# A two-layer tail of attention, masked network, linear attention and experts: the tail's attention turned, its counts and key sums spread

## The chip, the cores and the metric

One core of one Trainium2 chip runs the whole program. The metric is device time in microseconds, the median over repeated executions. TensorE (PE) multiplies matrices into PSUM, which has eight banks of 512 fp32 columns on 128 partitions. VectorE (DVE), ScalarE (ACT) and GpSimd (POOL) work on SBUF; the first two also read PSUM. SyncE (SP) issues most transfers. Each engine runs its own list in order and waits on semaphores.

## The reference, cut to what matters

Four blocks run over x of 1024 tokens and 128 features, with 6404 context rows. Each adds its result to x, and each takes a normalised x (mean and variance over the features).

```python
x = x + softmax(LN(x) @ ctx.T) @ ctx                      # first attention
# masked network, up to three steps; a step with k = 512 of 1536 features active
h = relu(LN(x) @ Wm.T * active);  x_new = h @ Wp.T
ck = relu(mean_over_tokens(x_new) @ Wc1.T) @ Wc2.T        # 1536 logits
new_mask = top 512 of softmax(ck);  done when under 70% of it is new
# linear attention: 16 heads of 8 features, keys and values from ctx
qh, kh, vh = heads(LN(y @ wq)), heads(LN(ctx @ wk)), heads(LN(ctx @ wv))
q1, k1 = relu(qh) + 1e-6, (relu(kh) + 1e-6) * mask
kv = einsum('bhnd,bhne->bhde', k1, vh * mask)             # per head 8 x 8
att = (q1 @ kv) / (q1 @ sum_n k1 + 1e-6)                  # then [heads, tokens, 8] is
x = x + LN(att.reshape(tokens, 128) @ dense_w + dense_b)  # read as [tokens, 128]
# experts: sigmoid gate, top 4 of 16, gated silu units of 64 features and a shared one
x = x + shared(LN(x)) + sum_e weight_e * expert_e(LN(x))
```

The `reshape` reads the 16 heads' results, laid out head by head, as rows of 128: sixteen successive tokens of one head make one row of the dense layer's input.

## The kernel before, in words

Features lie on the partitions and tokens on the columns, in two halves j of 512 tokens (`half(j)`). A first pass takes row maxima and projects the context to keys and values; a second pass takes the exponentials and their weighted sums. Both passes fill the span to about 223 us, and the change leaves them as they are. Products that need full precision are written as three fp32r products of high and low parts; others are fp32, which the trace shows as two passes for each product.

Behind them comes the tail, whose order on each engine is written out by hand. `layer_norm(k, j)` on VectorE (lines 842 to 871) is the second half of every normalisation: TensorE centres (`centre`, a product with a centring matrix) and later averages the squares (`variance`); ScalarE squares, then takes a logarithm and an exponential for the inverse root and squares that (`ln_squares`, `ln_root`, `ln_root_square`, lines 558 to 582); VectorE scales, forms the error of the root and refines. k is 1 for the network's input, 2 to 4 for the linear attention (input, query, output), 5 for the experts. PSUM banks are given by `LN_BANKS`, and each normalisation keeps its squares and roots in a scratch area of `ln_scratch`.

The tail's steps, with the lines that matter:

- The first attention ends in four VectorE steps for each half (lines 941 to 944): the inverse of the sum is refined once, the numerator multiplied, and x updated. VectorE also clamps the keys (`relu_k`, line 933) in two parts.
- `add_kv(part)` (line 1340) sums keys times values over the 51 context tiles into bank 3, in parts cut by `KV_CUTS`; they fill gaps of TensorE. Tiles 24 to 43 and 44 to 50 stand behind the network's products.
- The network's one step raises and lowers (`raise_tile`, `lower_tile`) with three banks in turn. Then come the mean over tokens, the first layer (32 values), the second layer (`second_layer`, 1536 logits in three banks), and the copies of the logits to SBUF (`copy_logits`).
- `sum_heads` (lines 1017 to 1030) turns the key sums into a block matrix `kv_b` for the numerators and one for the denominators, `k_den`, both 128 x 128.
- The attention has features on partitions: `attend` makes denominators and numerators for 512 tokens each, ScalarE takes the inverse (`att_inverse`), VectorE refines it and multiplies (`attended`), `turn` turns pieces of 32 columns, ScalarE and VectorE copy them, and `group` turns them again so that the reshaped rows stand on the columns. ScalarE copies them to `att`, and `dense` multiplies.
- Whether the network goes on is decided by counting. For each of 12 tiles of 128 logits VectorE compares 512 logits with the tile's own (`in_front_of_first`, lines 985 and 986), with a tie rule; TensorE sums the comparisons with a matrix of ones (13 products into bank 3, lines 1477 and 1480); VectorE counts and writes `go_on` (lines 1084 and 1085, the verdict). Every engine branches on it. With this data the network stops, and the branch called onward is run.
- Onward, x gets the base (x, network output and beta, line 1091), the fourth normalisation and the sum (line 1096). The fifth follows, the gate (line 1498, on ScalarE line 792, top 4 of 16 on VectorE lines 1108 to 1121) and the experts: `in_products` and `sum_up` for 18 pairs of unit and half, with the shares' rows broadcast by transfers through DRAM and multiplied in by GpSimd (line 533). Two transfers of a half each write x out.

`keep_busy(bank, n)` issues n products of no use between others.

## Time and profile before

| | us |
|---|---|
| median of 3 runs (358.88 to 360.24) | 360.0 |
| the profiled execution's own time | 360.56 |
| its span in the trace | 358.7 |
| TensorE, VectorE, ScalarE, GpSimd busy | 340.8, 271.3, 238.0, 121.1 |
| first and second pass | up to about 223 |
| tail | from there |

The busy times are sums over the whole span, so a high share says little of one stretch. The tail has to be read by its own stretches and its own timeline. A granted clock of 1.00 is TensorE's upper level, 0.50 its lower one. A row with x2 holds two instructions; its duration runs from the first start to the last end.

### The profile page before, as it was taken

The page shows a single profiled execution, that of the slowest core. Times are in us where ns is not written, and L with a number is a line of the kernel's source. Part 1 is how long each engine was busy: PE and PEld are TensorE (multiplying, and loading weights), DVE is VectorE, ACT ScalarE, POOL GpSimd, SP SyncE. Part 2 cuts the span into 40 slices and gives each one's busy share as a digit, 9 for nine tenths or more (in the row PEclk, how much of TensorE's full clock was granted, in tenths as well). Part 3 has the DMA queues.
Part 4 walks back from the last instruction along what each step waited for, and adds up shares of the span by engine and source line. Part 5 has one row for each costly group of instructions (what it writes and reads, how often), then busy time and mean ns, then how long its engine had stood idle before and what let it go on. Part 6 is the DMA issues. An engine that isn't in the chain of part 4 may idle for free.

```text
span 358.7 us, 5330 instructions
## 1 busy us (share of the span) xinstructions
PE 340.8 (95%) x1461; PEld 246.3 (69%) x1461; DVE 271.3 (76%) x456; ACT 238.0 (66%) x575; POOL 121.1 (34%) x112
## 2 busy tenths in 40 slices
PE   8999999999999999999999999999997998999994
PEld 5778778756888888888888887644732763767661
DVE  3999999987888988888888899950374886864232
ACT  3998898988878778877878776464346526733220
POOL 5523122217437347296665290000000000006850
PEclk9999999999999999999999999999976989999999
DMA  4121121750303305305113000000000002009901
GB/s 135 37 76 37 37 73 37 251 188 35 110 0 110 110 0 175 104 5 175 70 40 110 9 6 3 0 0 1 2 0 0 2 0 66 1 24 232 221 2 64
DMA packets 10603, 22.83 MB, mean 64 GB/s; under 512 B 2084, under 2 KB 3240, under 8 KB 10584
## 3 DMA queue, kind: packets, MB, share of 16 engines
q1 hardware_dynamic: 10144, 22.44, 20.9%
q10 hardware_dynamic: 440, 0.16, 0.2%
q8 instruction: 8, 0.13, 0.2%
q14 instruction: 11, 0.09, 0.1%
HBM read 15.32 MB, written 0.59 MB: 44 GB/s over the span
## 4 chain that ended last, share of the span: by engine, by line
PE 80%; ACT 10%; DVE 6%; issue 2%; POOL 1%; ACTq 0%; DVEq 0%; POOLq 0%
PE ps L1185 11%; PE ps L1309 7%; PE ps L1310 7%; PE ps L1304 7%; PE ps L1302 6%; PE ps L1303 6%; PE ps L1311 6%; PE ps L1523 4%; PE ps L1237 4%; PE ps L1226 4%; ACT junk L638 4%; PE ps L1340 3%; PE ps L1366 2%; PE ps L1504 2%; PE ps L1502 2%
## 5 line engine op out<-in xcount | busy, mean ns | idle before, releaser
L919 DVE TENSOR_TENSOR e_lo<-ps,e_hi 128x512 fp32r<-128x512 f32 (+1 forms) x102 | 70.0, 686 | 17.2 <-ACT ps L692 17.1
L691 ACT ACTIVATE e_hi<-ps 128x512 fp32r<-128x512 f32 (+1 forms) x102 | 60.6, 595 | 28.8 <-PE ps L1304 28.2
L922 DVE TENSOR_TENSOR e_sum<-ps,e_sum 128x512 f32<-128x512 f32 (+1 forms) x102 | 69.4, 681 | 0.0
L898 DVE TENSOR_REDUCE pmax<-ps 128x1 f32<-128x640 f32 (+1 forms) x80 | 61.9, 822 | 2.0 <-PE ps L1237 1.6
L692 ACT ACTIVATE ps<-ps 128x512 f32<-128x512 f32 (+1 forms) x102 | 60.7, 595 | 0.0
L533 POOL TENSOR_TENSOR e<-z 128x512 f32<-128x512 f32 x15 | 19.0, 1290 | 114.8 <-DMA z<-share_rows 110.7
L1237 PE MATMUL ps<-c_hi,y_hi 128*128 (+2 forms) x160 | 48.9, 387 | 3.8 <-ACT c_hi L611 2.3
L1304 PE MATMUL ps<-y_hi,w_lo 128*128 128x512 f32 x102 | 40.7, 399 | 0.0
L1302 PE MATMUL ps<-y_hi,w_hi 128*128 128x512 f32 x102 | 40.4, 396 | 0.0
L1303 PE MATMUL ps<-y_lo,w_hi 128*128 128x512 f32 x102 | 40.2, 394 | 0.0
L1309 PE MATMUL ps<-e_hi,cn_hi 128*128 128x512 f32 x100 | 39.7, 397 | 0.3 <-DVE e_lo L919 0.2
L1310 PE MATMUL ps<-e_lo,cn_hi 128*128 128x512 f32 x100 | 39.7, 397 | 0.0
L1311 PE MATMUL ps<-e_hi,cn_lo 128*128 128x512 f32 x100 | 38.8, 388 | 0.0
L1237 PEld LDWEIGHTS ps<-c_hi,y_hi 128*128 128x128 f32 x160 | 27.4, 188 | 15.4 <-DVE pmax L898 5.8
L504 POOL TENSOR_TENSOR cn_lo<-c_in,cn_hi 128x640 fp32r<-128x640 f32 x10 | 15.8, 1576 | 62.3 <-ACT cn_hi L698 62.3
L638 ACT ACTIVATE junk<-z 128x128 f32 (+1 forms) x102 | 30.2, 300 | 2.0
L1226 PE MATMUL ps<-w_kv,c_in 128*128 128x256 f32 x102 | 30.8, 383 | 0.0
L473 POOL TENSOR_TENSOR c_lo<-e,c_hi 128x640 f32 (+1 forms) x11 | 16.0, 1458 | 40.5 <-ACT e L616 40.5
L1130 DVE TENSOR_TENSOR z<-ps,c_in 128x512 f32<-128x512 f32 x16 | 11.0, 691 | 21.5 <-PE ps L1504 17.3
L799 ACT ACTIVATE c_in<-ps 128x512 f32<-128x512 f32 x18 | 10.6, 596 | 21.8 <-PE ps L1504 21.8
L1302 PEld LDWEIGHTS ps<-y_hi,w_hi 128*128 128x128 f32 x102 | 19.1, 188 | 5.1 <-issue 0.5
L1309 PEld LDWEIGHTS ps<-e_hi,cn_hi 128*128 128x128 f32 x100 | 18.7, 187 | 5.7 <-DVE e_lo L919 1.2
(231 smaller groups left out, 632.2 us busy)
## 6 DMA issues: line engine op xcount, KB each, us to landing
z<-share_rows SPq DMA_DIRECT2D x16, 256.0 KB, 7.7
c_in<-in_ctxT SPq DMA_DIRECT2D x10, 320.0 KB, 2.9
w_hi<-c_hi SPq DMA_DIRECT2D x10, 320.0 KB, 2.5
w_lo<-c_lo SPq DMA_DIRECT2D x10, 320.0 KB, 3.0
c_in<-in_ctx SPq DMA_DIRECT2D x10, 320.0 KB, 3.4
wm<-in_wmT SPq DMA_DIRECT2D x1, 768.0 KB, 5.0
wp<-in_wpT SPq DMA_DIRECT2D x1, 768.0 KB, 6.1
e<-in_e_win SPq DMA_DIRECT2D x1, 576.0 KB, 3.8
```

The source lines that it names most:

```text
L691: a.activation(e_hi[rows, buf, half(j)], bank, ACT.Exp)
L692: a.activation(bank, bank, ACT.Exp).then_inc(e_ready, 1)
L898: v.tensor_reduce(pmax[:, group, m:m + 1], ps[:, bank:bank + 2, 0:width], AX_XY, ALU.max)\
L919: v.tensor_tensor(e_lo[rows, buf, half(j)], bank, e_hi[rows, buf, half(j)].bitcast(F32), ALU.subtract).then_inc(p_ready, 1)
L922: v.tensor_tensor(e_sum[rows, half(j)], bank, e_sum[rows, half(j)], ALU.add)\
L1237: ins = mm(ps[:, bank + b, 0:width], w, c_hi[:, bass.ds(col, width)], start=True, stop=True)
L1302: mm(out, hi, y_hi[:, half(j)], start=True, stop=False)
L1303: mm(out, hi, y_lo[:, half(j)], start=False, stop=False)
L1304: mm(out, lo, y_hi[:, half(j)], start=False, stop=True).then_inc(s_ready, 1)
L1309: mm(out, hi, e_hi[rows, buf, half(j)], start=False, stop=False)
L1310: mm(out, hi, e_lo[rows, buf, half(j)], start=False, stop=False)
L1311: mm(out, lo, e_hi[rows, buf, half(j)], start=False, stop=stop).then_inc(p_free, 1)
```

## The change: what it does

- Start: `w_dense` is loaded in four parts, with its rows in another order (depth before head), behind ScalarE's table load; its mean is subtracted in steps of its own.
- First attention: VectorE makes `x_base` = inverse times numerator in three steps instead of four. TensorE adds the centred old x and the centred `x_base` in one PSUM group (`centre_first`, `centre_on`). GpSimd adds `x_base` into x, and clamps the later 27 key tiles. The same split is used for the second half of normalisation 2; the network's sum, with x and with beta, is made on GpSimd.
- Key sums: parts of 8, 6, 2, 8, 8, 6 and 13 tiles, between the products of normalisations 1 to 3; the second layer's three banks no longer stand together.
- Attention: the weights of each product are 64 tokens of q at a stride of 16, and the result has tokens on partitions. `k_den` is 128 x 16. Denominators lie on 64 x 256 of bank 3, numerators on four banks of 64 x 512. VectorE multiplies with the inverse as it copies out of PSUM; `group` turns 16 times. The second turning and its copies go.
- q: one clamping step with a constant `beta_eps` instead of two steps; the factor gamma moves into the normalisation's scaling.
- Counts: VectorE makes 8 of 12 comparisons, GpSimd 4 and the tie's product. The counting products stand behind the dense product and its first variance.
- Verdict: the first half of normalisation 4 stands ahead of it and the second half right behind, both before the branch. Normalisation 5 is centred from the base and from y with a scaled centring matrix `center_g`, summed in one PSUM group. The 14 `keep_busy` products ahead of the verdict go.
- Experts: the split of y into high and low parts is made on GpSimd, the gate in halves, the first two units' products ordered by which part of y they need. The last half of x is added and written out in two quarters. The output weights' load waits for the first x of the sum instead of the base.

```diff
-KV_CUTS = (0, 15, 18, 21, 24, 30, 36, 44, TILES)
-KV_FIRST = KV_CUTS[4]
+KV_CUTS = (0, 8, 14, 16, 24, 32, 38, TILES)
+KV_FIRST = 24
+NUM_BANKS = (4, 5, 6, 7)
+DEN_BANK = 3
+POOL_FIRST = 8
...
@@ gpsimd
+            pool.wait_ge(kv_tiles, GROUPS + 1)
+            g.tensor_scalar(z[:, KV_FIRST:TILES, 0:P], z[:, KV_FIRST:TILES, 0:P], 0.0, EPS6, ALU.max, ALU.add)\
+             .then_inc(kv_relu_rest, 1)
+            for j in range(NH):
+                pool.wait_ge(x_read, j + 1)
+                pool.wait_ge(w_set, j + 1)
+                g.tensor_tensor(x[:, half(j)], x[:, half(j)], x_base[:, half(j)], ALU.add).then_inc(x_moved, 1)
...
+            pool.wait_ge(row_capped, 1)
+            for f in range(POOL_FIRST, FT):
+                g.tensor_scalar(in_front[f], ck_row[:, 0:TOPK], ck_col[:, f:f + 1], None, ALU.is_lt).then_inc(front_pool, 1)
+            pool.wait_ge(tied, 1)
...
+            for j in range(NH):
+                pool.wait_ge(y5_high, j + 1)
+                g.tensor_tensor(y_lo[:, half(j)], y[:, half(j)], y_hi[:, half(j)].bitcast(F32), ALU.subtract)\
+                 .then_inc(y5_split, 1)
@@ scalar
+            rows = HEADS // len(NUM_BANKS)
+            for c in range(len(NUM_BANKS)):
+                part = slice(c * rows * DEPTH, (c + 1) * rows * DEPTH)
+                act.dma_start(w_dense[part, :], t["dense_w"][part, :].rearrange("(n d) m -> d n m", n=rows)).then_inc(dense_in, 16)
...
+            def attention(way, link):
+                act.wait_ge(way["den_set"], 1)
+                link(a.activation(att_den, ps[0:NB, DEN_BANK, 0:HEADS * HEADS], ACT.Ln, bias=eps6[0:NB, :]))
+                a.activation(att_den, att_den, ACT.Exp, scale=-1.0).then_inc(way["att_inv"], 1)
+                for j in range(NH):
+                    act.wait_ge(way["grouped"], j + 1)
+                    a.activation(att[:, half(j)], ps[:, j, :], ACT.Copy).then_inc(way["att_in"], 1)
@@ vector
-                link(v.tensor_tensor(w, ps[:, 4 + j, :], r, ALU.mult))
-                v.scalar_tensor_tensor(x[:, half(j)], w, -1.0 / P, x[:, half(j)], ALU.mult, ALU.add).then_inc(x_next, 1)
+                v.scalar_tensor_tensor(x_base[:, half(j)], ps[:, 4 + j, :], -1.0 / P, r, ALU.mult, ALU.mult).then_inc(w_set, 1)
...
+            queries(0, first, link)
+            sum_heads()
+            bank_maximum(0, 0, link)
+            queries(1, first, link)
+            bank_maximum(0, 1, link)
+            bank_maximum(0, 2, link)
+            logits_max(link)
+            own_logits(0, link)
...
+            attended(first, link)
+            for f in range(POOL_FIRST):
                 in_front_of_first(f, link)
+            layer_norm(4, 0)
             dve.wait_ge(ranks_ready, 1)
             ...
+            layer_norm(4, 1)
             dve.wait_ge(verdict, 1)
@@ tensor
+            def attend(way):
+                keep_busy(DEN_BANK, 3)
+                pe.wait_ge(way["q_set"], NH)
                 pe.wait_ge(kv_heads, 2)
+                by_row = q[:].rearrange("p (b n) -> p n b", n=HEADS)
                 for n in range(HEADS):
+                    ins = mm(ps[0:NB, DEN_BANK, n * HEADS:(n + 1) * HEADS], by_row[:, n, :], k_den[:], start=True, stop=True)
+                ins.then_inc(way["den_set"], 1)
+                keep_busy(0, 2)
+                rows = HEADS // len(NUM_BANKS)
+                for c, bank in enumerate(NUM_BANKS):
+                    by_depth = ps[0:NB, bank, :].rearrange("p (d n h) -> p n d h", n=rows, h=HEADS)
+                    for n in range(rows):
+                        ins = mm(by_depth[:, n], by_row[:, c * rows + n, :], kv_b[:].rearrange("p (d h) -> p d h", h=HEADS),
+                                 start=True, stop=True)
+                    ins.then_inc(way["num_set"], 1)
+                    if c % 2 == 1:
+                        keep_busy(0, c + 1)
...
+            second_layer(1)
+            second_layer(2)
+            pe.wait_ge(kv_heads, 2)
+            keep_busy(DEN_BANK, 3)
             logit_columns(0)
+            attend(first)
+            group(first)
+            dense(first)
+            variance(4, 0)
+            for f in range(POOL_FIRST):
                 pe.wait_ge(front_set, f + 1)
+                mm(ps[:, 3, :], ones_r[:], in_front[f], start=(f == 0), stop=False)
...
+            variance(4, 1)
             pe.wait_ge(verdict, 1)
...
+            for j in range(NH):
+                pe.wait_ge(x_based, j + 1)
+                mm(ps[:, LN_BANKS[5][j][0], :], center[:], x_base[:, half(j)], start=True, stop=False)
+            for j in range(NH):
+                pe.wait_ge(ln_out, NH * 4 + j + 1)
+                centre_on(5, j, center_g, y)
                 variance(5, j)
...
+            keep_busy(5, 4)
+            gate_products(0)
+            keep_busy(5, 4)
```

## Rows read from the trace of the kernel before

**Rows 1.** The page: its head and its chain of waits, by engine.
```profile
span 358.7 us, 5330 instructions
...
PE 80%; ACT 10%; DVE 6%; issue 2%; POOL 1%; ACTq 0%; DVEq 0%; POOLq 0%
```
**Rows 2.** Stretches: from:to, length, each engine's busy time (instructions), granted clock, DMA share, GB/s.
```profile
265.10:275.30 10.20, 9.51 (x11) 2.68 (x9) 5.22 (x9) 3.85 (x7) 0.00 (x0) 0.50 0.00 0
...
284.50:289.00 4.50, 4.50 (x36) 4.08 (x35) 4.21 (x12) 1.93 (x4) 0.00 (x0) 1.00 0.01 4
289.00:292.50 3.50, 3.50 (x9) 2.53 (x9) 3.50 (x10) 0.00 (x0) 0.00 (x0) 0.51 0.00 0
...
300.50:311.00 10.50, 9.01 (x37) 5.34 (x37) 7.85 (x12) 6.01 (x10) 0.00 (x0) 1.00 0.00 1
...
316.20:353.40 37.20, 37.15 (x134) 24.27 (x134) 13.54 (x20) 10.41 (x18) 18.98 (x15) 1.00 0.51 116
```
**Rows 3.** Timeline 226 to 238 us: start, duration, engine, line, instruction [idle before].
```profile
226.27 3.51 PE L1340 MATMUL ps<-z 128*128 128x130 f32 x30
...
228.04 0.69 DVE L944 SCALAR_TENSOR_TENSOR x<-e,x 128x512 f32<-128x512 f32 x1
...
229.62 1.02 PE L1185 MATMUL ps<-x,center 128*128 128x512 f32 x2
...
232.49 0.69 ACT L575 ACTIVATE e<-ps,eps 128x512 f32<-128x512 f32 x1 [1.22 <-PE ps L1185]
...
233.87 0.69 DVE L854 SCALAR_TENSOR_TENSOR y<-ps,e 128x512 f32<-128x512 f32 x1 [0.42 <-ACT e L576]
...
234.95 0.75 DVE L860 SCALAR_TENSOR_TENSOR e<-ps,eps,e 128x512 f32<-128x512 f32 x1 [0.39 <-ACT e L581]
...
236.58 1.96 PE L1185 MATMUL ps<-y,wm 128*128 128x512 f32 x4 [0.41 <-DVE y L865]
```
**Rows 4.** Timeline 261 to 277 us: key sums, second layer, second query product, its variance, q.
```profile
261.66 0.16 DVE L1021 COPY kv_s<-ps 128x2 f32<-128x2 f32 x1 [6.32 <-PE ps L1340]
...
263.37 3.78 PE L1185 MATMUL ps<-wc,r_b 32*128 32x512 f32 x6 [0.88 <-DVE r_b L963]
...
267.07 2.08 PE L1185 MATMUL ps<-y,w_q 128*128 128x512 f32 x2
...
269.84 2.07 PE L1185 MATMUL ps<-z,mean_w 128*128 128x512 f32 x2 [0.69 <-ACT z L569]
...
276.17 0.43 DVE L1037 TENSOR_SCALAR c_in<-c_in 128x512 f32<-128x512 f32 x1
```
**Rows 5.** Timeline of short TensorE instructions: logit columns, regroupings, gate.
```profile
281.04 0.90 PE L1396 MATMUL ps<-ident,e 1*128 1x1 f32 x12
...
284.51 3.71 PE L1420 MATMUL ps<-ident,z 32*128 32x32 f32 x32
...
310.26 0.99 PE L1498 MATMUL ps<-gate_w,y 128*128 128x16 f32 x8
```
**Rows 6.** Timeline 289 to 302 us: comparisons, first step behind the verdict, centring.
```profile
289.37 1.66 DVE L986 TENSOR_SCALAR e_lo<-e,ck_col 128x512 fp32r<-128x512 f32 x4
...
294.87 1.41 DVE L1091 SCALAR_TENSOR_TENSOR x<-x,beta_c,e_sum 128x512 f32<-128x512 f32 x2 [0.73 <-DVE go_on L1085]
...
300.50 1.12 PE L1185 MATMUL ps<-x,center 128*128 128x512 f32 x2 [0.40 <-DVE x L1096]
```
**Rows 7.** GpSimd's groups by shape: busy us, mean ns of one, idle before.
```profile
L533 POOL TENSOR_TENSOR e<-z 128x512 f32<-128x512 f32 x15 | 19.0, 1290 | 114.8 <-DMA z<-share_rows 110.7 <-PE ps L1523 4.0
...
L478 POOL TENSOR_TENSOR y_lo<-y,y_hi 128x512 fp32r<-128x512 f32 x2 | 3.0, 1520 | 6.3 <-ACT y_hi L668 6.3
L512 POOL CAST c_hi<-e 128x1152 fp32r<-128x1152 f32 x2 | 2.3, 1148 | 0.0
```
**Rows 8.** Timeline at 13 us: VectorE's refinement while GpSimd subtracts from 13.10.
```profile
13.04 0.69 DVE L865 SCALAR_TENSOR_TENSOR y<-z,y 128x512 f32<-128x512 f32 x1
```
**Rows 9.** Timeline at 9 us: VectorE's first scaling, behind w_dense's mean.
```profile
9.29 0.75 DVE L854 SCALAR_TENSOR_TENSOR y<-ps,y_scale,z 128x512 f32<-128x512 f32 x1 [1.07 <-ACT z L576]
```

More of the change, by code:

```diff
@@ L425, in _ @@
                 sp.dma_start(share[at:at + EH, u, :], share_rows[n:n + 1, :].to_broadcast([EH, L])).then_inc(share_in[u], 16)
-            for j in range(NH):
-                sp.wait_ge(fin_set, j + 1)
-                sp.dma_start(t["out"][:, half(j)], x[:, half(j)]).then_inc(out_done, 16)
-            sp.wait_ge(out_done, 16 * NH)
+            for n, cols in enumerate((half(0), quarter(0), quarter(1))):
+                sp.wait_ge(fin_set, n + 1)
+                sp.dma_start(t["out"][:, cols], x[:, cols]).then_inc(out_done, 16)
+            sp.wait_ge(out_done, 16 * 3)
         @block.gpsimd
@@ L809, in _ @@
             further_step(1)
-            copy_logits(1)
+            for b in range(FULL // HALF):
+                copy_logits(1, b)
             act.wait_ge(verdict, 2)
@@ L818, in _ @@
                     ln_root_square(k, j, again)
-            for j in range(NH):
-                att_inverse(j, again, link_on)
-            regroup(again, link_on)
+            attention(again, link_on)
             act.br("act_onward")
@@ L1149, in _ @@
             spread_r1(1)
-            logits_max(1, link_on)
+            for b in range(FULL // HALF):
+                bank_maximum(1, b, link_on)
+            logits_max(link_on)
             own_logits(1, link_on)
@@ L1270, in _ @@
                 differ(0, part, 16, 1)
[L1271 removed]
+            pe.wait_ge(centred, 3)
             project(1, 0, 1, 0, 1, True)
@@ L1342, in add_kv, with centre_on, centre_first @@
                     ins.then_inc(kv_sum, 1)
+            def centre_on(k, j, weights, source, way=first):
+                mm(ps[:, LN_BANKS[k][j][0], :], weights[:], source[:, half(j)], start=False, stop=True).then_inc(way["ln"][0], 1)
+            def centre_first(k, j):
+                mm(ps[:, LN_BANKS[k][j][0], :], center[:], x[:, half(j)], start=True, stop=False).then_inc(x_read, 1)
+            centre_first(1, 0)
             pe.wait_ge(kv_relu, 1)
             add_kv(0)
-            for j in range(NH):
-                pe.wait_ge(x_next, j + 1)
-                centre(1, j, x)
-                add_kv(1 + j)
-                variance(1, j)
-            add_kv(3)
+            pe.wait_ge(w_set, 1)
+            centre_on(1, 0, center, x_base)
+            centre_first(1, 1)
+            variance(1, 0)
+            pe.wait_ge(w_set, 2)
+            centre_on(1, 1, center, x_base)
+            add_kv(1)
+            variance(1, 1)
+            pe.wait_ge(x_moved, NH)
+            centre_first(2, 1)
+            add_kv(2)
             pe.wait_ge(late_in, 16 * N_LATE)
@@ L1426, in dense @@
                 for j in range(NH):
+                    pe.wait_ge(way["att_in"], j + 1)
                     one(ps[:, LN_BANKS[4][j][0], :], w_dense[:], att[:, half(j)], way["ln"][0])
-                for j in range(NH):
-                    variance(4, j, way)
+            pe.wait_ge(centred, 4)
             pe.wait_ge(ln_out, NH + 1)
@@ L1547, in _ @@
             nc.switch_bb("pe_further", parent=fork)
+            pe.wait_ge(ln_out, 5 * NH)
             further_step(1)
             first_layer(1)
-            second_layer(1)
+            pe.wait_ge(r1_set, 2)
+            for b in range(FULL // HALF):
+                second_layer(b)
             logit_columns(1)
```

365 lines of the change are left out of this document (173 added, 192 removed).

## The prediction

> **What bounds the kernel now.** I read the chain of waits on the page first: 80% of it is TensorE, 10% ScalarE, 6% VectorE [rows 1]. Then the table by stages from 223 us on, since nothing but two loads at the start changes before [rows 2], and in it the stretches where TensorE waits or the granted clock is at its lower level. The reader is to see three kinds. From 316.2 us TensorE is busy 37.15 of 37.20 us, at the full clock: nothing of the change can shorten that by much. From 265.1 to 275.3 and from 289.0 to 292.5 the granted clock is at its lower level, 1.2 GHz (0.50, 0.51), with TensorE on the path. In between VectorE and ScalarE hand halves of 512 tokens to and fro. Last came the timelines of these stretches [rows 3 to 6], since what is worth something depends on which instruction is late there, and for what.
>
> All times below are on the profile's clock; where I write "now" it is the old kernel. The profiled execution took 360.56 us (span 358.7, 1.86 around it), 0.56 above the median of 360.0. I sum against 360.56 and take 0.56 off at the end.
>
> **Step 1, end of the first attention, first normalisation.** Now the query is centred at 229.62, because 30 instructions of 15 key tiles (3.51 us, so 0.234 a tile) stand ahead on TensorE, though x would be there at about 228.75 [rows 3]. Afterwards the old x is centred ahead (a product of 512 fp32 columns is two passes of 0.43, 0.86 of issue and 0.16 until the result), then 8 tiles (1.87): from 226.2 to 228.9. VectorE's three steps instead of four are done at 228.0, when now the fourth begins [rows 3]. So the centring ends 0.7 earlier. Its normalisation goes on as now (root at 232.49, scaling at 233.87, first use at 236.58), but TensorE's list has grown: variance, centring, 6 tiles, variance (which waits for a square until about 233.7), centring, 2 tiles end at 235.95. First use 235.95, gain 0.65. The new wait of TensorE for GpSimd's addition into x, with all later TensorE work queued behind it, is free: 1.29 us for a half [rows 7], begun at 230.2, done at 231.5, wanted at 234.6. Ahead of it on GpSimd's queue stands the clamping of 27 key tiles, 3456 columns; by the cast's 1.0 ns a column [rows 7] that is 3.5 us, and GpSimd has nothing else to do until then. The two-layer network behind is unchanged: 18 products of 0.86 back to back.
>
> **Step 2, key sums spread out.** Now VectorE waits 6.32 us for the key sums [rows 4], the second layer's six passes start at 263.37 and take 3.78 instead of 2.6, the second query product takes 2.08, its variance 2.07, and the second half of q is ready at 276.60 [rows 4]. Afterwards TensorE issues from 251.7: 8 tiles (253.6), centring (254.45), query product 0, bias and first layer (255.7), variance (256.6), 8 tiles (258.5), variance (259.3), 6 tiles (260.7), query product 1 (the value it wants is ready at 260.4; 261.6), one logit bank (262.5), 13 tiles (265.5), variance (266.4). ScalarE's root then starts at 266.55; root and exponential take 1.38 until the scaling, the three VectorE steps 0.72 + 0.78 + 0.72 [rows 3], one clamping instead of two 0.55 with its gap: 4.15. q is ready at 270.7, 5.9 earlier than now, 5.25 of it won here. Some 3.3 of that is the clock: 1.2 on the logits, 1.05 each on query product and variance. The key sums themselves come later (265.7 against 261.66), but only the denominator waits for them, and they are spread by 267.1.
>
> **Step 3, attention with tokens on partitions.** It replaces four wide products, four reciprocal passes, 64 turnings and six wide copies by 16 + 16 products with 64 weight columns, each two passes: 64 short instructions. No row has this shape. Nearest are the 8 gate passes (16 moving columns, 0.99, so 0.12 each) and the 32 regroupings (3.71, 0.116 each); the 12 single columns (0.90, 0.07) bound it below. I take 0.117; the bounds on 64 are -3.0 and +0.45 [rows 5]. The schedule: the logit columns wait for ScalarE's copies (269.7) and end at 270.6, three cover products 271.3, denominators 275.05, two cover products 275.5, numerators with two more 279.7. The inverse has only 256 columns; two ScalarE and two VectorE steps at 0.45 to 0.5 are done at 277.15, hidden. VectorE's last piece takes 0.78 (0.75 for a step of 512 columns with a PSUM input [rows 3]): 280.7. Sixteen turnings 1.87, dense products 1.72, a variance 0.86: 285.3. VectorE has 8 of 12 comparisons done at 284.4, behind the pieces: four take 1.66 [rows 6], four that are cut in two about 0.5 each. GpSimd starts its four at 273.0, with a product behind: at 0.58 each (a cast of 1152 columns takes 1.148) or at 1.29 (its two-operand price) it ends at 276.7 to 279.5 [rows 7], and is wanted at 287. So 13 counting products run back to back. One takes 0.23: of the 134 passes in 37.15 us of the expert stretch 36 are of 0.43 and 8 turnings of 0.12, which leaves 0.23 for the 90 others [rows 2]. That is 3.0: 288.3, one VectorE step waits out the normalisation until 289.1, verdict written at 290.1 against 294.14 now, 0.73 ahead of VectorE's next step [rows 6]. Of the 5.9 only 4.0 are left: counting now stands behind attention and dense on TensorE, no longer beside the copies.
>
> **Step 4, behind the verdict.** Now VectorE resumes 0.73 behind the verdict, and a base sum, two normalisations and two sums follow before the centring at 300.50 [rows 6]. Afterwards base and first normalisation exist already. Branch 0.75 (0 to 0.8: TensorE's own branch is not shown now, and lies now behind 14 cover products that are taken away), two centrings of the base 1.72, and the scaled centring starts at 292.6: 7.9 earlier. From there the order of waits is the same as now. The split of y moves to GpSimd, about 1.5 a half instead of 0.73, and the gate's exponential is split in halves: one lengthens by about what the other saves; I take +0.05, bounds -0.5 and +0.8. SP's load of the output weights now waits for the first x instead of the base, so it starts at about 294 instead of 296; first use and the shares' copies queued behind it come after 308. The expert stretch of 37.2 stays. Sum without clock: -7.85.
>
> **Step 5, edges.** Four small loads now stand on ScalarE's queue behind its table load, and w_dense's mean waits for them. VectorE idles 1.07 us there [rows 9]: 0, at worst +0.5. The last addition in two pieces costs an instruction and halves the last transfer: 0, bounds -0.4 and +0.2.
>
> **Step 6, the clock.** From 284.5 to 289.0 TensorE issued mainly 32 short regroupings, and behind them the clock was at half for 3.5 us; behind the waits and narrow logit products before 265.1 it was at half for 10.2 [rows 2]. The denominators are 3.75 us of short instructions with waits ahead of them. So I forecast one fall of the shorter kind, in the numerators. Price: four cover products 0.2 each, 16 short ones between 0 (their issue binds) and 1.9 (doubled), near the lower end 0.4: +1.2.
>
> Sum: 360.56 - 7.85 + 1.2 = 353.9, less 0.56: **353.4 us**.
>
> GpSimd's work now runs beside VectorE's. Now one such pair exists: VectorE's refinement with two SBUF inputs at 13.04 took its usual 0.69 beside GpSimd's subtraction, which took 1.5 rather than 1.29 [rows 7, 8]. So GpSimd pays. The Trainium skill (GPSIMD Engine Reference, section Specifications) says that GpSimd shares its SBUF interfaces with VectorE and that VectorE instructions with two SBUF inputs contend; if VectorE paid as well, by that rule the sum would be 354.1.
>
> **Rivals.**
> No fall of the clock: the cover products hold it; both falls now follow stretches that have none [rows 2]. Against it speak the 3.75 us of short ones between them. 353.4 - 1.2 = 352.2. Chance 0.25.
> VectorE pays for GpSimd: each VectorE step beside it doubled. Only the last refinement of the second half, beside the subtraction, lies on the path (0.69); the others have 1 us or more of room: 354.1. Against it stands the pair at 13 us. Chance 0.1.
> Half clock through the whole attention, to the verdict: one of the two stretches now was 10.2 long. On 352.2 come 8 cover products +1.6, dense and variance +2.6, counts 13 x 0.2 = +2.6 and short ones +0.4, less 0.9 for the four cover products that VectorE's last piece hides: 358.5. Chance 0.12.
> Slower: the same fall, held until the last normalisation, because TensorE waits there again and the 14 cover products are gone. The first variance +0.86, three centrings and a variance +3.4, cover and the first expert products +1: 363.8. It decides if the clock isn't full again by about 285. For it: no cover stands between verdict and gate; against it: from 300.5 to 311, with the same waits, the clock holds now (1.00, [rows 2]). Chance 0.05.
> That the change doesn't do what it says: GpSimd's counts too late. That needs over 3 us for one of its comparisons, where [rows 7] show 0.58 to 1.29 for such a size. 355. Chance 0.03.
>
> **Numbers.** The forecast has 0.45. Its own bounds are 349.5 (short ones, gate and end all low) and 355.2 (all high, with the start). The range 349.8 to 357.2 holds these but for their outermost, the first two rivals and the late counts, and stops short of the two long half clocks, 0.17. A measurement of this kernel can tell about 0.5% (1.8 us) from no change. Below 358.2 lie forecast, the first two rivals, late counts and some of the 358.5 case: faster 0.88; same 0.07, the rest of that case; slower 0.05.
>
> **What would show it.** Step 1: the first product of the network 0.65 earlier. Step 2: second half of q at about 270.7, full clock until 271. Step 3: 0.117 a short instruction, verdict at 290 to 291.5, no wait of TensorE for GpSimd. Step 4: the scaled centring within 2.6 us of the verdict. Step 6: one stretch of 0.50 between 272 and 280. Wrong it is if the clock is at half behind 285, if a short product takes 0.2, or if VectorE's steps beside GpSimd are longer than 0.75.

## The result, and the profile after

The changed kernel takes 358.6 us (median of 20 runs, 357.14 to 360.51) against 360.35 for the kernel before (20 runs beside them): a ratio of 0.995, 95% interval 0.9934 to 0.9966. The interval leaves out 1, so there is a gain, but of 1.75 us instead of the forecast 6.6. 358.6 lies outside the forecast range, and above the 358.2 up to which the prediction counted a time as faster.

In the profiles of this study the first sum of the denominators on TensorE comes between 223.1 and 226.4 us, with all but the same work ahead of it. So the table counts from it (223.35 us in the profile before, 223.53 in the one after). Each column is one execution; the profiled one of the changed kernel took 359.11 us. The forecast column is the prediction's own chain, its 1.2 us for the clock laid on the attention.

| us from the first sum of denominators | before | forecast | after | four edits together (below) |
|---|---|---|---|---|
| first product of the network | 13.23 | 12.60 | 14.88 | 12.60 |
| second half of q ready | 53.25 | 47.35 | 50.22 | 47.46 |
| verdict written | 70.79 | 67.95 | 73.06 | 67.20 |
| scaled centring starts | 77.15 | 70.45 | 75.59 | 69.74 |
| turning of the expert weights | 92.88 | 86.23 | 91.74 | 84.62 |
| end of the span | 135.35 | 128.70 | 133.87 | 126.86 |

Read downwards, the forecast is missed by 2.28 up to the first product, by 0.59 up to q, by 2.24 up to the verdict, by 0.03 up to the centring, by 0.37 up to the turning and by -0.34 up to the end: 5.17 us, all of the miss (5.2).

The page of the changed kernel, its head and its chain of waits, answering [rows 1]: but for 3% of "issue" instead of 2% and 0% of GpSimd instead of 1% it looks as before; what went wrong is not to be seen at this level.

```profile
span 357.4 us, 5353 instructions
...
PE 80%; ACT 10%; DVE 6%; issue 3%; ACTq 0%; POOL 0%; DVEq 0%; POOLq 0%
```

The timeline of the changed kernel around the end of the first attention, answering [rows 3] (start, duration, engine, line, instruction). GpSimd clamps 27 key tiles for 11.87 us, until 227.53. VectorE's clamp of the 24 others begins under it and takes 4.99, until 229.15; so the value steps (L981) begin at 229.07 instead of 225.86 (5.54 instead of 2.51 behind the first sum). Its step L982 on the second half takes 1.34 beside GpSimd's addition into x.

```profile
215.66 11.87 POOL L541 TENSOR_SCALAR z<-z 128x3456 f32<-128x3456 f32 x1
...
224.16 4.99 DVE L973 TENSOR_SCALAR z<-z 128x3072 f32<-128x3072 f32 x1
229.07 0.67 DVE L981 TENSOR_TENSOR e<-ps,e 128x512 f32<-128x512 f32 x1
...
231.34 1.27 POOL L546 TENSOR_TENSOR x<-x,c_in 128x512 f32<-128x512 f32 x1 [3.81 <-DVE c_in L983]
...
231.82 1.34 DVE L982 SCALAR_TENSOR_TENSOR e<-e 128x512 f32<-128x512 f32 x1
...
238.41 1.88 PE L1215 MATMUL ps<-y,wm 128*128 128x512 f32 x4
```

The same view further on: twice a refinement (L902, two SBUF inputs, 0.69 by itself) lies beside a GpSimd instruction that began before it, and the first query product and the last normalisation wait for it. The error step L897, with one input in PSUM, begins before the same subtraction, and neither is longer for it (0.75 and 1.29). Steps of that kind (L959 and L962) also began and ran beside GpSimd's long clamp at their usual 0.67 to 0.69.

```profile
255.30 1.27 POOL L552 TENSOR_TENSOR c_in<-x,e_sum 128x512 f32<-128x512 f32 x1 [4.36 <-ACT e_sum L769]
...
255.54 1.58 DVE L902 SCALAR_TENSOR_TENSOR y<-e,y 128x512 f32<-128x512 f32 x1
...
257.17 1.12 PE L1215 MATMUL ps<-y,w_q 128*128 128x512 f32 x2 [0.21 <-DVE y L902]
...
307.24 0.75 DVE L897 SCALAR_TENSOR_TENSOR e<-ps,eps,e 128x512 f32<-128x512 f32 x1
...
307.66 1.29 POOL L566 TENSOR_TENSOR y_lo<-y,y_hi 128x512 fp32r<-128x512 f32 x1 [23.59 <-ACT y_hi L827]
...
308.02 1.48 DVE L902 SCALAR_TENSOR_TENSOR y<-e,y 128x512 f32<-128x512 f32 x1
```

The stretches of the changed kernel around the attention, answering [rows 2] (from:to, length, busy time by engine, granted clock, DMA share, GB/s): one fall to 0.50, the 1.2 GHz level, as the first one before of 10.2 us, but 7.5 us later; no second one behind it.

```profile
262.00:272.60 10.60, 10.34 (x53) 6.23 (x52) 7.30 (x15) 6.06 (x10) 0.00 (x0) 1.00 0.00 0
272.60:282.90 10.30, 10.30 (x62) 8.86 (x63) 5.43 (x11) 0.88 (x2) 6.77 (x5) 0.50 0.01 2
282.90:300.00 17.10, 15.78 (x70) 9.89 (x68) 11.10 (x25) 6.47 (x10) 1.16 (x1) 1.00 0.00 0
```

TensorE's timeline in it, answering [rows 5]: the 32 denominator products take 0.116 each at the lower level; 16 numerator products take 0.20 each at the lower level and 0.128 at the full one. Three cover products (L1215) take 0.97 at the full level and 1.65 in the fall, and the denominators, whose q is ready at 273.75, wait for these.

```profile
271.31 0.97 PE L1215 MATMUL ps<-cn_hi,ones_r 128*128 128x512 f32 x3
272.54 1.39 PE L1438 MATMUL ps<-ident,e 1*128 1x1 f32 x12 [0.26 <-ACT e L780]
273.86 1.65 PE L1215 MATMUL ps<-cn_hi,ones_r 128*128 128x512 f32 x3
275.44 3.71 PE L1451 MATMUL ps<-k_den,z 128*64 128x16 f32 x32
279.07 1.22 PE L1215 MATMUL ps<-cn_hi,ones_r 128*128 128x512 f32 x2
280.23 3.25 PE L1458 MATMUL ps<-kv_b,z 128*64 128x128 f32 x16
283.40 0.73 PE L1215 MATMUL ps<-cn_hi,ones_r 128*128 128x512 f32 x2
284.07 2.05 PE L1458 MATMUL ps<-kv_b,z 128*64 128x128 f32 x16
```

### The profile page after: what moved, and what is told of

It is laid out like the page before. It is cut to its first block, busy times and chain, and to the rows that moved or that the text cites. A ratio compares the mean times of both kernels' runs of the same rounds, so it can differ in the third digit from the quotient of the medians.

```text
span 357.4 us, 5353 instructions
## 1 busy us (share of the span) xinstructions
PE 340.1 (95%) x1471; PEld 247.2 (69%) x1471; DVE 266.6 (75%) x446; ACT 232.9 (65%) x570; POOL 150.8 (42%) x125
## 4 chain that ended last, share of the span: by engine, by line
PE 80%; ACT 10%; DVE 6%; issue 3%; ACTq 0%; POOL 0%; DVEq 0%; POOLq 0%
PE ps L1215 10%; PE ps L1334 6%; PE ps L1339 6%; PE ps L1340 6%; PE ps L1332 6%; PE ps L1333 6%; PE ps L1341 6%; PE ps L1587 4%; PE ps L1267 4%; PE ps L1256 4%; ACT junk L685 4%; PE ps L1370 3%; PE ps L1578 2%; PE ps L1576 2%; PE ps L1577 2%
## 5 line engine op out<-in xcount | busy, mean ns | idle before, releaser
L959 DVE TENSOR_TENSOR e_lo<-ps,e_hi 128x512 fp32r<-128x512 f32 (+1 forms) x102 | 69.9, 686 | 17.1 <-ACT ps L739 17.1
L962 DVE TENSOR_TENSOR e_sum<-ps,e_sum 128x512 f32<-128x512 f32 (+1 forms) x102 | 69.3, 680 | 0.0
```

Source lines behind the costliest of these rows:

```text
L959: v.tensor_tensor(e_lo[rows, buf, half(j)], bank, e_hi[rows, buf, half(j)].bitcast(F32), ALU.subtract).then_inc(p_ready, 1)
L962: v.tensor_tensor(e_sum[rows, half(j)], bank, e_sum[rows, half(j)], ALU.add)\
```

## The experiments

Two theories stood at the start for the first 2.28 us and the two refinements: VectorE pays for GpSimd, or TensorE's longer list sets these dates by itself. For the attention: the cover products shorten the time at the lower clock level, or they only stand in the way. Each ratio is to the kernel before, timed beside the run, with its 95% interval (medians there 360.79 to 361.17 us), so differences of some tenths between the totals of two runs say little, and the dates of the profiles are compared. Line numbers are each kernel's own; "the changed kernel" is the base of every diff unless another run is named.

**The later key tiles back on VectorE.**

```diff
             pool.wait_ge(kv_tiles, GROUPS + 1)
-            g.tensor_scalar(z[:, KV_FIRST:TILES, 0:P], z[:, KV_FIRST:TILES, 0:P], 0.0, EPS6, ALU.max, ALU.add)\
-             .then_inc(kv_relu_rest, 1)
...
                 v.scalar_tensor_tensor(x_base[:, half(j)], ps[:, 4 + j, :], -1.0 / P, r, ALU.mult, ALU.mult).then_inc(w_set, 1)
+            v.tensor_scalar(z[:, KV_FIRST:TILES, 0:P], z[:, KV_FIRST:TILES, 0:P], 0.0, EPS6, ALU.max, ALU.add)\
+             .then_inc(kv_relu_rest, 1)
```

> The clamping of the 27 later key tiles goes from GpSimd back to VectorE, behind the two value steps; all else is the changed kernel. Theory (VectorE pays for GpSimd): the clamping of the first 24 tiles takes about 1.75 us again instead of 4.99, the first scaled half of x starts at 226.2 instead of 228.9, the first product of the network at 236.1 instead of 238.4, and the total falls by 2.3 to 356.3. Rival (TensorE's longer list sets the date, the slow clamping lies in slack): the clamping is short again but the first product stays at 238.4, and the total stays within 0.5 of 358.6. Second rival (the clamping was slow by itself, because of its position in memory): it stays near 5 us.

356.21 us, ratio 0.9873 (0.9825 to 0.9921). Its timeline at the same place:

```profile
224.81 1.74 DVE L970 TENSOR_SCALAR z<-z 128x3072 f32<-128x3072 f32 x1
...
231.44 2.02 DVE L982 TENSOR_SCALAR z<-z 128x3456 f32<-128x3456 f32 x1
...
231.70 2.76 POOL L543 TENSOR_TENSOR x<-x,c_in 128x512 f32<-128x512 f32 x1 [1.46 <-PE ps L1379]
...
236.77 1.88 PE L1214 MATMUL ps<-y,wm 128*128 128x512 f32 x4
```

The first product is 12.60 behind the first sum of denominators, the forecast's date to the hundredth, so TensorE's list was right and the clamp was the whole miss of this part. The rows show the reverse too: GpSimd's addition, which began 0.26 after VectorE's second clamp, took 2.76 instead of 1.27. In all these rows the one that begins later waits.

**GpSimd's clamp in nine pieces.**

```diff
-            g.tensor_scalar(z[:, KV_FIRST:TILES, 0:P], z[:, KV_FIRST:TILES, 0:P], 0.0, EPS6, ALU.max, ALU.add)\
-             .then_inc(kv_relu_rest, 1)
+            for n in range(KV_FIRST, TILES, 3):
+                g.tensor_scalar(z[:, n:n + 3, 0:P], z[:, n:n + 3, 0:P], 0.0, EPS6, ALU.max, ALU.add).then_inc(kv_relu_rest, 1)
...
-            pe.wait_ge(kv_relu_rest, 1)
+            pe.wait_ge(kv_relu_rest, (TILES - KV_FIRST) // 3)
```

> GpSimd clamps its 27 key tiles in nine instructions of three tiles instead of one of 27; all else is the changed kernel. Times from the first sum of denominators (223.53 in the changed kernel). Theory (a VectorE instruction is held until the GpSimd instruction under way ends, and then goes at its own speed): VectorE's clamp takes its 1.74 us and at most one piece, about 1.3, more, so 1.8 to 3.1 instead of 4.99; the first product of the network comes 2 to 3 us earlier than the changed kernel's 14.9, and the GpSimd piece beside it takes the wait (over 2.5 us). Rival (the two share a rate as long as both have work): VectorE's clamp stays above 4 us, and no GpSimd piece stands out. Second rival (one long instruction was slow by itself): the nine pieces add up to well below 11.9 us.

356.6 us, ratio 0.9891 (0.9847 to 0.9934); first product at 13.07.

```profile
215.80 16.89 POOL L542 TENSOR_SCALAR z<-z 128x384 f32<-128x384 f32 x9
222.12 4.28 POOL L542 TENSOR_SCALAR z<-z 128x384 f32<-128x384 f32 x1
...
224.30 1.74 DVE L973 TENSOR_SCALAR z<-z 128x3072 f32<-128x3072 f32 x1
```

VectorE's clamp is at its own speed although GpSimd has the same work left, and GpSimd's pieces add up to 16.89 instead of 11.87. A shared rate would have slowed both: this rival falls, and so does the second, since the pieces don't add up to less. One engine is held while the other goes at its own speed. But who is held isn't as simple as in the rows above. The second row is the fifth piece by itself: it took 4.28, the others 1.50, and by the profile it had begun 2.18 before VectorE's clamp. So here the instruction that began earlier was the longer one, and what decides is not settled. The first product gained 1.81, not the 2 to 3 expected: GpSimd's pieces last until 232.69, its additions into x come late, and TensorE's second centring of x, at 235.33, waits for them (0.21). The clamp in one instruction costs GpSimd 3.4 ns a column (11.87 over 3456), not the 1.0 of the cast [rows 7].

**The base sum behind the refinement.**

```diff
                     pool.wait_ge(x_moved, NH)
+                    pool.wait_ge(ln_out, NH * 2 + 1)
                     g.tensor_tensor(x_base[:, half(j)], x[:, half(j)], xn[:, half(j)], ALU.add).then_inc(base_sum, 1)
```

> GpSimd's second base sum waits until VectorE has refined the first half of the second normalisation; all else is the changed kernel. Theory (VectorE pays): that refinement takes 0.69 us instead of 1.58, the first query product starts 0.9 earlier (256.3 instead of 257.17), TensorE's list behind it moves with it, the verdict comes 0.9 earlier and the total is 357.7. Rival (the date is set by TensorE's list further behind): refinement short, query product earlier, but the second half of q stays at 273.7 and the total at 358.6.

359.0 us, ratio 0.9944 (0.9912 to 0.9975): in total no difference from the changed kernel that can be seen. In the profile the refinement takes 0.69, the query product starts 33.27 behind the first sum of denominators instead of 33.64, q is ready at 49.75 instead of 50.22 and the verdict at 72.64 instead of 73.06. Of 0.9 won on VectorE only 0.4 arrives, since TensorE is still busy with the second half's centring (L1376 of the changed kernel, 255.93 to 256.95) when y comes. Between the first product and q it is now 34.86; the forecast had 34.75.

**The split of y behind the last refinement.**

```diff
                 pool.wait_ge(y5_high, j + 1)
+                pool.wait_ge(ln_out, NH * 6)
...
+                    if n == 0:
+                        gate_products(1)
                     pe.wait_ge(y5_split, j + 1)
...
-                if n == 1:
-                    gate_products(1)
                 in_products(n)
```

> GpSimd's two subtractions for the split of y wait until the last refinement is done, and the gate products of the second half stand ahead of the products that need the split; all else is the changed kernel. Theory (VectorE pays): the last refinement takes 0.69 us instead of 1.48, the gate's second exponential ends 0.65 earlier and so do the turning of the weights (314.6 instead of 315.27) and the end: 357.95. Rival (the chain from the table load or the first expert products binds there): refinement short, turning within 0.2 of 315.27, total 358.6.

359.02 us, ratio 0.9963 (0.9932 to 0.9994). The refinement took 0.69, but from the verdict to the turning it is 18.52 instead of 18.68. The timeline shows where the gain went:

```profile
310.41 2.52 POOL L567 TENSOR_TENSOR y_lo<-y,y_hi 128x512 fp32r<-128x512 f32 x2 [23.41 <-DVE y L903]
...
310.41 0.55 DVE L1135 RECIPROCAL gate<-gate 128x64 f32<-128x64 f32 x1
...
311.68 1.30 DVE L1134 TENSOR_SCALAR gate<-gate 128x64 f32<-128x64 f32 x1 [0.26 <-ACT gate L831]
```

An addition of a constant to 64 columns, 0.19 by itself, took 1.30: it ends at 312.98, 0.05 behind the second subtraction. The reciprocal of as many columns, which began with the first one, kept its 0.55, and the four maxima that began under it kept their 0.42. So not the size seems to count but the form of the instruction. In the changed kernel too this addition is held (0.67 at 310.91).

**The second subtraction behind the gate's addition too.** The edit above, and one wait more:

```diff
                 pool.wait_ge(ln_out, NH * 6)
+                if j:
+                    pool.wait_ge(topped, LT // NH + 1)
```

> As in the run with GpSimd's subtractions behind the last refinement, and the second of them also waits until VectorE has taken the first maxima of the second half of the gate. Theory (that run's gain was given back because VectorE's small addition, 64 columns, was held for 1.30 us until the second subtraction ended): the addition takes 0.19 us, and from the verdict to the turning of the weights it is 17.5 us instead of 18.7 in the changed kernel and 18.5 in that run. Rival (the table load and the expert products ahead of the turning bind): within 0.2 of 18.5.

357.72 us, ratio 0.9924 (0.9896 to 0.9952). The addition takes 0.20, and from the verdict to the turning it is 17.98: better than the rival's 18.5, short of the expected 17.5. TensorE now waits 0.79 for the second subtraction, with the turning queued behind the products that need it. Releasing GpSimd right behind the addition (in the runs below) gives 17.42, the expected figure.

**No three covers ahead of the denominators.**

```diff
             def attend(way):
-                keep_busy(DEN_BANK, 3)
```

> The three cover products between the logit columns and the denominators are left out; all else is the changed kernel. Theory (the clock fell before they were issued, and at its lower level they only cost): denominators start when the second half of q is there, about 274.0 instead of 275.44, the granted clock is at 0.50 for the same 10 us, group and verdict come 1.0 to 1.5 earlier, total 357.3. Rival (they shorten the stretch at the lower level): it lasts longer by about as much as the start is earlier, all 32 numerator products take 0.2 us, and the total is 358.6 or above.

358.48 us, ratio 0.9944 (0.9912 to 0.9977). From q to the verdict 21.83 instead of 22.84. It looks like the theory, but in this execution the fall was 6.8 us long, not 10.2, and the first experiment, with the covers and also 6.8, has 21.92. So it did not tell them apart.

It did show that the code alone doesn't set the length of the fall. The changed kernel, the runs with the base sum and with the split, and this first experiment issue the same from q to the verdict; their falls were of 10.2, 10.2, 3.4 and 6.8 us and began 49.1, 49.6, 54.5 and 49.6 us behind the first sum of denominators. One row of the run with the split:

```profile
280.90:284.40 3.50, 3.50 (x14) 2.85 (x15) 1.33 (x3) 0.89 (x2) 3.50 (x4) 0.51 0.02 5
```

Over the 20 timed runs of the changed kernel, ten have a mean granted clock of 0.981 to 0.983 and take 359.5 on average, nine of 0.986 to 0.987 take 357.9, one of 0.992 takes 357.1: much of the spread between runs goes with the clock, of which this fall is the largest part in the profile.

**No cover products in the attention.**

```diff
             def attend(way):
-                keep_busy(DEN_BANK, 3)
...
                 ins.then_inc(way["den_set"], 1)
-                keep_busy(0, 2)
...
                     ins.then_inc(way["num_set"], 1)
-                    if c % 2 == 1:
-                        keep_busy(0, c + 1)
...
-            keep_busy(DEN_BANK, 3)
             logit_columns(0)
```

> All 14 cover products of the attention are left out (three ahead of the logit columns, three ahead of the denominators, two behind them, two and four behind the numerators); all else is the changed kernel. From the second half of q to the verdict it was 22.84 us with 10.2 us at the lower clock level, 21.9 with 6.8 and 21.5 with 3.4. Theory (they hold the clock): at 0.50 for 10 us or longer, past the numerators, dense products or counts at the lower level too, 23 to 25 us. Rival (they do nothing for it and only stand in the way): the fall is as before, and the stretch is 1 us shorter at the same length of the fall, 20.5 to 21.8.

357.29 us, ratio 0.9904 (0.9874 to 0.9934). From q to the verdict 19.99, with a fall of 10.2:

```profile
271.70:281.90 10.20, 9.67 (x67) 9.68 (x68) 6.68 (x13) 1.27 (x3) 6.17 (x4) 0.50 0.01 2
281.90:300.00 18.10, 14.86 (x58) 8.42 (x56) 11.49 (x24) 8.28 (x13) 1.76 (x2) 1.00 0.10 29
```

Between these two executions, with falls of the same length, the covers cost 22.84 - 19.99 = 2.85 us, and in this one neither dense products nor counts meet the lower level without them. The timed runs say less. Six of the twelve, the profiled one among them, took 355.4 to 356.7 us, the other six 357.9 to 358.8; four of these have a mean clock of 0.978 to 0.979, below every one of the 20 runs of the changed kernel (0.981 and more). So without covers the lower level seems to last longer in some executions. That the covers hold nothing isn't shown; what is shown is that they cost more than they give, 1.3 us by the medians.

**Three and four edits together.** First the three: clamp, base sum, split.

> Three edits together: the later key tiles clamped on VectorE, the second base sum behind the refinement, GpSimd's subtractions behind the refinement and the gate's addition. Theory (each VectorE step that GpSimd held stood on the path by itself): the gains add, 2.3 + 0.4 + 1.2 = 3.9, so 354.7. Rival (what is won ahead is waited out later, since TensorE or ScalarE is late next): no more than the first one alone, 356.2.

355.17 us, ratio 0.9844 (0.9799 to 0.9888). First product 12.59, q 47.46, from the verdict to the turning 17.99: each gain is there beside the others, 2.3, 0.5 and 0.7, so 3.4 us instead of 3.9, as the third is the one of the run before it and not the expected 1.2. Then also no covers, and the second subtraction released by the addition:

```diff
-                    pool.wait_ge(topped, LT // NH + 1)
+                    pool.wait_ge(gate_one, NH)
...
-                link(v.tensor_scalar(some, some, 1.0, None, ALU.add))
+                v.tensor_scalar(some, some, 1.0, None, ALU.add).then_inc(gate_one, 1)
+                dve.wait_ge(gate_one, j + 1)
```

> The three edits together, the second subtraction released right behind the gate's addition instead of the maxima, and all 14 cover products of the attention left out. Theory (the covers cost their length and hold no clock): from the second half of q to the verdict 19.5 to 20.1 us whatever the length of the fall, from the verdict to the turning 17.4 instead of 17.98, so 2 us below the three edits (355.2): 353.2. Rival (the run without covers was short for another reason): 21.4 and 355.

351.41 us, ratio 0.9741 (0.9715 to 0.9766): faster than both kernels, and 2 us below the prediction's 353.4. Its dates are the last column of the table; from q to the verdict 19.74 with a fall of 6.8, from the verdict to the turning 17.42. By the dates of the two profiles it ends 2.23 earlier than the three edits, where 2 was expected.

```profile
span 350.4 us, 5328 instructions
...
PE 82%; ACT 9%; DVE 4%; issue 3%; POOL 1%; ACTq 0%; DVEq 0%; POOLq 0%
```

**The key sums last.** On top of that run; the logit columns are issued between denominators and numerators, and VectorE makes the heads' sums behind the second half of q:

```diff
+            variance(3, 1)
             add_kv(6)
-            variance(3, 1)
...
-            logit_columns(0)
-            attend(first)
+            attend(first, lambda: logit_columns(0))
...
-            sum_heads()
-            bank_maximum(0, 0, link)
             queries(1, first, link)
+            sum_heads()
+            bank_maximum(0, 0, link)
```

> The run before, and the second query variance moved ahead of the last 13 key tiles, the heads' sums behind the second half of q on VectorE, the logit columns behind the denominators. Theory (with 26 key passes ahead of it the variance was late, and the key sums have the room): second half of q 2.5 us earlier than there, denominators 1.9 earlier since the heads' sums end last, verdict 1.5 to 2 earlier, 351.5. Rival (the logit columns, now later, make the maxima, the comparisons and GpSimd's counts late): TensorE waits for the counts and the verdict is not earlier: 353.2.

351.99 us, ratio 0.9759 (0.9731 to 0.9787): not faster than the run before. q is ready 3.0 earlier (44.49) and the denominators start 1.6 earlier (45.88), but the columns, which filled a wait of TensorE there, now stand between the products:

```profile
269.82 3.67 PE L1455 MATMUL ps<-k_den,z 128*64 128x16 f32 x32 [0.79 <-DVE k_den L1062]
273.43 1.44 PE L1443 MATMUL ps<-ident,e 1*128 1x1 f32 x12
274.80 6.35 PE L1462 MATMUL ps<-kv_b,z 128*64 128x128 f32 x32
...
283.87 3.54 PE L1220 MATMUL ps<-z,w_dense 128*128 128x512 f32 x4
```

The group starts at 57.98, there 57.79. Counts and comparisons were not late. In this execution the clock fell a second time, in the dense products, which took 3.54 instead of 1.98. The rival was right that it brings nothing, for another reason.

**Four covers behind the last numerators**, on top of it, where TensorE waits for VectorE anyway:

```diff
                     ins.then_inc(way["num_set"], 1)
+                keep_busy(0, 4)
```

> The run with the key sums last, and four cover products between the last numerators and the turnings, where TensorE waits 0.78 us for VectorE; nothing else. There the clock fell a second time, 59.7 us behind the first sum of denominators, and the dense products took 3.54 us instead of 1.98. Theory (covers hold no clock, only their place decides what they cost): the second fall comes or not as it did without them, and the group starts 0 to 0.8 later; total 351.7 to 352.8. Rival (they do hold it, where the short products end): no second fall, dense products 1.98, verdict 1 to 1.6 earlier, total 350.4.

352.61 us, ratio 0.9763 (0.974 to 0.9786). The profile has no second fall (verdict 67.32), but the time is no better than without, and of the six timed runs there, the profiled one included, only two have the low mean clock of 0.980. One execution without a second fall is no proof; the time speaks for neither.

**GpSimd's comparisons on VectorE.**

```diff
-POOL_FIRST = 8
+POOL_FIRST = FT
```

> VectorE makes all 12 comparisons of the first counts, GpSimd only the ties; all else is the changed kernel. Theory (GpSimd's share lay beside other work and VectorE has room for it: four more comparisons at 0.42 end at 292.1, and TensorE wants them at 293.8 to 294.7): verdict as in the changed kernel for the same length of the fall, total 358.6 within 0.7. Rival (their spread to GpSimd was worth its 1.7 us): verdict 1 us or more later, 359.6.

358.53 us, ratio 0.994 (0.9917 to 0.9963). With a fall of 10.2 in both, the verdict is at 73.08, in the changed kernel at 73.06:

```profile
290.74 0.87 DVE L1024 TENSOR_SCALAR y_hi<-e,ck_col 128x512 fp32r<-128x512 f32 x2
291.53 0.87 DVE L1024 TENSOR_SCALAR y_lo<-e,ck_col 128x512 fp32r<-128x512 f32 x2
...
293.95 0.75 DVE L885 SCALAR_TENSOR_TENSOR y<-ps,dense_bc,z 128x512 f32<-128x512 f32 x1 [1.55 <-ACT z L619]
```

VectorE waits 1.55 behind them all the same. This part of the change moves work and, as far as can be seen, no time.

## Why the prediction was wrong, by its steps

**Step 1 failed in one sentence: that GpSimd's clamp is free.** Its price was 11.87, not 3.5, so it reached into VectorE's clamp, and that was held until it ended (227.53; VectorE finished 1.62 later, about its own 1.74). TensorE's list, the other term, was right: without the hold it runs without a wait, and the first product comes at 12.60. The prediction's own sign for this, a VectorE step beside GpSimd longer than 0.75, showed in four steps (4.99, 1.34, 1.58 and 1.48).

**The evidence was misread.** From [rows 8] I concluded that GpSimd pays. VectorE's refinement had begun at 13.04, GpSimd's subtraction at 13.10; the later one paid, and that was GpSimd. It paid more than I read: the 1.5 of [rows 7] is the mean of 1.76 beside the refinement and 1.28 for the second subtraction. In the changed kernel the order is the other one: three VectorE steps with two SBUF inputs end 0.55 us behind the GpSimd instruction that had begun before them (at 231.34, 255.30 and 307.66), and in the run with the split the gate's addition ends 0.05 behind. The Trainium skill (GPSIMD Engine Reference, section Specifications) names VectorE instructions with two SBUF inputs or in a two-port mode as contending with GpSimd. The traces agree for the first kind, 0.69 to 1.58 for the refinement. The clamp, 1.74 to 4.99, has one input; that it runs in such a mode is an inference from its speed, 0.57 ns a column (1.74 over 3072) against the refinement's 1.35 (0.69 over 512). The rival "VectorE pays" had the right mechanism with a chance of 0.1, but priced it as a doubling at one place (0.7). It was a hold at five places, in one as long as was left of an 11.87 us instruction. The clamp's lay on the path with 2.28 us and the first refinement's with 0.4; the last refinement's and the gate addition's, freed together and with the gate products moved ahead, gave 1.26 (18.68 to 17.42). The remaining one, beside the addition into x, was still there when the first product came at 12.60, so it cost nothing.

**Step 2** held but for the first of these refinements: with the base sum out of the way q is 34.86 behind the first product, forecast 34.75.

**Step 3** had the unit price of the denominators right (0.117 against 0.116) and its tail too: from the group to the verdict 9.4 forecast, 9.41 measured. The numerators it priced too low: 0.128 at the full level, 0.35 us for 32. GpSimd's comparisons, at 1.56 each and 2.07 for the first, above my 0.58 to 1.29, were still not waited for.

**Step 6 was mis-sized.** I forecast one short fall inside the numerators for 1.2 us, so 20.6 from q to the verdict (19.4 without a fall). It was one fall, but of 10.2 us, it began ahead of the denominators, and I had let three covers ahead of them and two behind cost their full-clock time: 22.84, so 3.4 over 19.4 instead of 1.2. The 2.24 us missed are 1.09 ahead of the denominators, 0.59 up to the numerators and 0.55 up to the group. The length is one part of it. The run with the split had the fall that I forecast, 3.4 us in the numerators and the covers before them, and still took 21.48, 0.9 too long. The price is the other: 16 numerators cost 1.2 more at the lower level (3.25 against 2.05), where I had 0.4. The bounds of the sum, 349.5 to 355.2 (355.35 by its own terms), left out the 0 to 1.9 of that very term. The rival "half clock through the whole attention" named 358.5, near the result, but dense products and counts ran at the full level, and 2.28 of the miss lie in step 1, so it is near by coincidence. The Trainium skill (TensorE: Matmul & The Clock Gate, Part 1: The HAM clock gate) says that the gate's watch runs free of the kernel, so the same kernel changes level at different places; the traces agree, with falls that begin 49.1, 49.6 and 54.5 us behind the same product. A single length taken from one profile was therefore no basis for the term.

**Step 4** was right at the branch: 2.53 from the verdict to the scaled centring, forecast 2.5. From there to the turning it was 0.37 longer than forecast, inside the bound of 0.8. The split of y on GpSimd is where it lies, by the holds named above: freeing the refinement alone gave 0.16, freeing the gate's addition too 0.70, both with the gate products moved. So the forecast gain of 7.85 was lost ahead of the verdict, not behind it. **Step 5**: from the turning to the end it was 0.34 shorter than forecast, inside the bounds; no run tests whether the last addition in two pieces did it. The slower rival, a lower clock behind the verdict, shows in no profile.

**What stays open:** what sets off the fall and what would prevent it. The runs with and without the three covers, or all 14, don't settle it, as the fall differs between executions of the same code; the second fall of one execution with the key sums last is not explained. What decides which engine is held stays open as well. Besides the GpSimd piece of 4.28 us there is a second earlier instruction that paid: with the key sums last, a GpSimd comparison from 280.95 on took 2.62 instead of 1.56 while five comparisons of VectorE began under it and kept their times. And the inverse's last step (two SBUF inputs, 64 partitions) kept its 0.42 beside a GpSimd comparison in eleven of the twelve profiles that have the pair, and took 0.70 in one.

## What to carry to other kernels

Before work goes to GpSimd, list the VectorE instructions that can fall into its time: above all steps with two SBUF inputs and constant operations from SBUF to SBUF. In the changed kernel five such steps that began under a GpSimd instruction were held until it ended; one of 256 columns and two of a single column were not. So put GpSimd's work beside steps that read PSUM, behind the last such step, or cut it into short pieces. When a profile shows who paid in such a pair, look at which began first before taking it for a rule. Cover products are a cost like any other where TensorE is on the path: take them out once and time many executions, since one profile shows only one length of the fall.

## What the runs showed of the hardware that was not expected

GpSimd's time for an operation with constants is 3.0 (a comparison or an addition of 512 columns, 1.55) to 3.4 ns a column (the clamp), more than its two-operand addition (1.27 for 512, 2.5 ns), where the cast has 1.0. The hold goes both ways: GpSimd's addition took 2.76 beside VectorE's 2.02 us clamp. TensorE's products with 64 weight columns and 16 moving ones take 0.116 us at either clock level.
